# Local attention: next selections and third maxima ahead of scores and values, and identity matmuls into unread banks

## The edit

A helper is added that issues n matmuls of the identity (128 x 128, f16) with the first 512 columns of the masks (f16) into a bank; nothing reads what they write, since the next real matmul there starts its accumulation anew. It is called with 6 behind the front, twice with 4 in each of slots 0 and 1, with 2 ahead of the first maximum of each item from the third on, and with 2 ahead of each value product, all behind the waits that make the bank free. In a slot, the second part of the events (the picks of the next item and the third maximum) and the first half of the scores now stand ahead of the value product. On ScalarE the first half of the exponentials stands ahead of the copy of psO. VectorE's program is the same.

```diff
--- before.py
+++ after.py
@@ -392,6 +392,10 @@
         def bank_of(u):
             return M.ps[:, 5 + u % 3, :]
 
+        def keep_streaming(bank, n):
+            for _ in range(n):
+                nc.tensor.matmul(bank, M.identH[:, :], masks[:, 0, 0:CH], start=True, stop=True)
+
 
         def events_pe(pe, a, e):
             for u in range(a, e):
@@ -422,6 +426,8 @@
                     _, i, j = EVENTS[u]
                     c, n = ITEMS[i]
                     part = slice(j * Q4, (j + 1) * Q4)
+                    if i >= 2:
+                        keep_streaming(bank, 2 if j == 0 else 0)
                     if j == 0:
                         pe.wait_ge(read, AT["pick", i, 1] + 1)
                     for y, t in enumerate(tiles(c)):
@@ -590,6 +596,7 @@
             pe.wait_ge(read, max(AT["v", y] for y, at in enumerate(WITH) if at <= c) + 1)
             if i:
                 pe.wait_ge(o_out, i)
+            keep_streaming(psO, 2)
             for y, t in enumerate(tiles(c)):
                 w, kn = queries(t), keys(t)
                 for j in range(GH):
@@ -610,13 +617,18 @@
                 pe.wait_ge(w_in, 16 * len(loads))
                 pe.wait_ge(padded, 1)
                 events_pe(pe, 0, FRONT)
+                keep_streaming(psO, 6)
                 for s in range(NI + 3):
                     events_pe(pe, CUTS[s][0], CUTS[s][1])
+                    if s < 2:
+                        keep_streaming(psO, 4)
+                    events_pe(pe, CUTS[s][1], CUTS[s][2])
+                    if 0 <= s - 1 < NI:
+                        score(pe, s - 1, 0)
+                    if s < 2:
+                        keep_streaming(psO, 4)
                     if 0 <= s - 2 < NI:
                         values(pe, s - 2)
-                    if 0 <= s - 1 < NI:
-                        score(pe, s - 1, 0)
-                    events_pe(pe, CUTS[s][1], CUTS[s][2])
                     if 0 <= s - 1 < NI:
                         score(pe, s - 1, 1)
                     events_pe(pe, CUTS[s][2], CUTS[s][3])
@@ -627,10 +639,11 @@
                 act.wait_ge(w_in, 16 * len(loads))
                 highs_act(act, 0, FRONT)
                 for s in range(NI + 3):
+                    if 0 <= s - 1 < NI:
+                        exps(act, s - 1, 0)
                     if 0 <= s - 2 < NI:
                         copy_out(act, s - 2)
                     if 0 <= s - 1 < NI:
-                        exps(act, s - 1, 0)
                         exps(act, s - 1, 1)
                     highs_act(act, CUTS[s][0], CUTS[s][3])
 
```

## The computation

```python
def _local_attention(x, w_qkv, b_qkv, w_proj, b_proj):   # x: 1 x 2048 x 128, layer-normalized
    b, n, c = x.shape
    h, hd, w, e = (16, 8, 32, 16)                        # heads, head size, window, extension
    g = n // w
    qkv = (x @ w_qkv.T + b_qkv).reshape(b, n, 3, h, hd).transpose(2, 0, 3, 1, 4)
    q, k, v = (qkv[0], qkv[1], qkv[2])
    qw = q.reshape(b, h, g, w, hd)
    kp, vp = pad(k, e), pad(v, e)                        # e zeros at either end of the tokens
    idx = jnp.arange(g)[:, None] * w + jnp.arange(w + 2 * e)[None, :]
    dots = jnp.einsum('bhgqd,bhgkd->bhgqk', qw, kp[:, :, idx]) * hd ** -0.5
    dots = where(valid, dots, -inf)
    attn = softmax(dots)
    out = jnp.einsum('bhgqk,bhgkd->bhgqd', attn, vp[:, :, idx])
    return out.transpose(...).reshape(b, n, c) @ w_proj.T + b_proj
```

## The kernel as it stood

| | before |
|---|---|
| median of 3 runs | 2202.39 us (2196.37 to 2211.92) |
| the profiled execution | 2196.95 us, span 2195.1 us |
| mean granted TensorE clock in it | 0.869 |
| TensorE (PE) busy over the span | 1929.5 us (88%) |
| VectorE (DVE) busy | 1558.8 us (71%) |
| ScalarE (ACT) busy | 1204.1 us (55%) |
| local attention, from its first matmul | from 28 us to just over 200 us |

### Its profile

The page is one execution under the profiler, slowest core; times in us unless marked ns, Lnnn a source line. Parts: engine busy times, 40 slices in busy tenths (PEclk is TensorE's granted clock), DMA queues, the critical chain, the costliest instruction groups (busy, mean ns, idle before and its releaser), DMA issues. The chain is left out here.

```text
span 2195.1 us, 35568 instructions
## 1 busy us (share of the span) xinstructions
PE 1929.5 (88%) x13775; PEld 809.6 (37%) x13775; DVE 1558.8 (71%) x2761; ACT 1204.1 (55%) x1652; POOL 336.3 (15%) x211
## 2 busy tenths in 40 slices
PE   5996455999999999999999999996999889986897
PEld 2665342333333333333333333333222222224565
DVE  5565976777676767767777777766787898873666
ACT  2232115776676766667766676543345677763222
POOL 2000003331312212222122121003300000000210
PEclk8565777999999999999999999997566899985999
DMA  1000000000000000000000000001000000000000
GB/s 51 2 2 12 0 21 20 1 1 1 1 1 1 1 1 1 1 1 1 1 1 1 1 1 1 1 1 53 1 1 1 1 1 1 1 1 12 19 22 26
DMA packets 11005, 14.76 MB, mean 7 GB/s; under 512 B 2016, under 2 KB 8928, under 8 KB 10336
## 3 DMA queue, kind: packets, MB, share of 16 engines
q1 hardware_dynamic: 10848, 12.61, 1.8%
HBM read 11.56 MB, written 1.05 MB: 6 GB/s over the span
## 5 line engine op out<-in xcount | busy, mean ns | idle before, releaser
L1239 DVE TENSOR_TENSOR ca_acc<-ca_acc,ca_prob 128x1024 f32<-128x1024 f32 x480 | 633.5, 1320 | 90.0 <-ACT ca_prob L1186 56.6
L1186 ACT ACTIVATE ca_prob<-ps,ca_shift 128x1024 f32<-128x1024 f32 x512 | 542.0, 1110 | 154.4 <-PE ps L1119 153.7
L1129 PE MATMUL ps<-ca_prob,ca_v 128*64 128x512 f32 x2048 | 503.4, 613 | 0.0
L1771 ACT ACTIVATE gq_prob<-ps 128x1024 f32<-128x1024 f32 (+3 forms) x320 | 272.2, 896 | 157.4 <-PE ps L1742 84.9
L1111 PE MATMUL ps<-ca_qhh,ca_kT 128*128 128x512 f16 x1024 | 274.3, 387 | 36.7 <-ACT ca_prob L1186 32.2
L1675 DVE TENSOR_REDUCE gq_part<-ps 128x1 f32<-128x512 f32 x384 | 241.0, 683 | 48.2 <-PE ps L1620 46.5
L1620 PE MATMUL ps<-gq_k,gq_qall 32*128 32x512 f16 (+3 forms) x640 | 201.9, 415 | 32.6 <-DVE gq_part L1675 21.1
L1129 PEld LDWEIGHTS ps<-ca_prob,ca_v 128*64 128x64 f32 x2048 | 126.1, 138 | 263.8 <-issue 258.4
L1065 POOL TENSOR_TENSOR ca_rnorm<-ca_norm,ca_minus_half 128x16 f32<-128x16 f32 x32 | 115.2, 3599 | 573.8 <-DVE ca_norm L1037 573.8
L1762 PE MATMUL ps<-gq_prob,gq_v 128*32 128x512 f32 (+3 forms) x1280 | 187.4, 665 | 0.3 <-ACT gq_o L1777 0.2
L1119 PE MATMUL ps<-ca_qlo,ca_kT 64*128 64x512 f16 x1024 | 159.8, 391 | 0.0
(11 more groups left out here) (275 smaller groups left out, 2456.6 us busy)
## 6 DMA issues: line engine op xcount, KB each, us to landing
mx_wgu<-in_mx_wgu SPq DMA_DIRECT2D x8, 256.0 KB, 2.6
ca_w<-in_ca_w SPq DMA_DIRECT2D x1, 1536.0 KB, 5.9
la_masks<-in_la_masks SPq DMA_DIRECT2D x1, 1040.0 KB, 5.1
x<-in_x SPq DMA_DIRECT2D x4, 256.0 KB, 3.5
gq_cos<-in_gq_cos SPq DMA_DIRECT2D x1, 1024.0 KB, 5.2
gq_sin<-in_gq_sin SPq DMA_DIRECT2D x1, 1024.0 KB, 7.0
mx_wd<-in_mx_wd SPq DMA_DIRECT2D x8, 128.0 KB, 2.5
out<-x SPq DMA_DIRECT2D x4, 256.0 KB, 2.3
```

The source lines that it names most:

```text
L1129: last = nc.tensor.matmul(psO[c % 2][j * DH:(j + 1) * DH, :], v[n % 2][:, kt, j * DH:(j + 1) * DH], prob[:, G % HELD, j, :], start=(kt == ...
L1186: nc.scalar.activation(prob[:, G % HELD, :, :], psS[G % 2], ACT.Exp, bias=shift[:, 0:1], scale=1.0 / (K_UP * Q_UP)).then_inc(probs, 1)
L1239: nc.vector.tensor_tensor(a, a, prob[:, G % HELD, :, :], ALU.add).then_inc(added, 1)
L1771: nc.scalar.activation(prob[:, S % HELD, :, a:CH], psS[S % 2][:, :, a:CH], ACT.Exp, scale=SC).then_inc(probs, 1)
```

## Forecast, written ahead of the run

TensorE, at the lower clock for much of the stage, was taken to bound local attention. 52 us from the clock, less 21 us of matmuls with 8 us hidden, net 39, taken as 37: 2165 us, range 2140 to 2212 us.

## Timing with the edit

Faster: a run takes 0.95% less time than it did.

| | before | after |
|---|---|---|
| median of 20 runs each | 2201.0 us (2192.55 to 2214.12) | 2183.55 us (2169.01 to 2199.41) |
| ratio after to before | | 0.9905, 95% interval 0.988 to 0.9929 |
| span of the profiled execution | 2195.1 us | 2171.5 us |
| mean granted clock in it | 0.869 | 0.896 |
| last addition to x in local attention starts at | 206.5 us | 185.4 us |

The median fell by 17.5 us, a little under 1%; 37 us were forecast. Disturbed runs, one of 2605.5 us at a mean clock of 0.666 among them, are left out of every ratio and of the ranges given for changed kernels. A ratio with its interval is a comparison of its own, not the quotient of the two medians (0.992 here). In the traces local attention ends 21.1 us earlier and the span is 23.6 us shorter, so in this pair about nine tenths come from this stage.

What follows compares the result with a forecast made beforehand.

Steps and rivals of the forecast that it cites:

- main mechanism: Local attention: identity matmuls where TensorE otherwise waits, with the clock expected to hold at 1.00 in most slots; 37 us net.
- The clock term: Local attention slots: about 17 of 20 at clock 0.50 would each save 3.1 us at 1.00, 52 us.
- stretches that still fall: Local attention: some stretches still drop to clock 0.50, so the net 39 us was taken as 37 us.
- 17 of 20 slots at 3.1 us each: Local attention: slots now at clock 0.50, one slot taking 9.52 us there and 6.44 us at 1.00; 52 us saved.
- The price of the identity matmuls: TensorE in local attention: 98 matmuls cost 21 us at clock 1.00, of which 8 us fall into existing gaps.
- the other side of the prediction: Local attention: clock stays 0.50, matmuls add 41 us, order gives back about 10; 2233 us. Slower by over 1%: chance 0.14.
- the step that failed: Local attention slots: picks and third maxima moved ahead let VectorE's additions run beside scores and values; no us in the sum.
- a gain of over 1%: Whole kernel: faster by over 1%, chance 0.66, against 0.20 for within 1% and 0.14 for slower by over 1%.

## Review

### Why the prediction had the main mechanism right and the gain twice too large

**The main cause.** The time fell because the identity matmuls inside the slots keep TensorE's clock up in local attention. The granted clock over that stage rose from 0.58 to 0.87, and in the profiled executions the stage ended 21 us earlier; the median of the whole kernel fell by 17.5 us. With all 98 identity matmuls and the old order the kernel took 2161.82 us against 2198.97 (ratio 0.981); with the new order and none of them, 2202.84 us (1.0016), at a clock of 0.53; with the new order and only the 22 at the start, 2198.89 us (1.0003), at 0.55; with the new order and only the 76 in the slots, 2175.99 us (0.9905), as much as the whole change. So the gain is theirs, and it is the ones that come in every slot that carry it.

**What bounds the stage.** The prediction said TensorE at the lower clock, from 24.18 busy us of 25 at 0.50. That held: what raised the clock shortened the stage, and the new order, which was to relieve VectorE's waits, did not.

**The clock term, forecast as 52 us less 2 us for stretches that still fall.** A granted clock of 0.58 over 179 us is 150 us at 0.50; 0.87 over 158 us is 41 us. By the slot that took 9.52 us at 0.50 and 6.44 us at 1.00, a microsecond at 0.50 holds 0.676 us of work at full clock, so the 109 us taken off are worth an estimated 35 us. This term was mis-sized most, by 15 us. The 150 us at 0.50 held only an estimated 49 us to be saved, not 52, since "17 of 20 slots at 3.1 us each" counted the short slots of the last chunk as full ones. And 41 us are still at 0.50, the last chunk from 166 us on and falls early and between, which is 13 us of loss where 2 were allowed.

**The price of the identity matmuls, forecast as 21 us less 8 us hidden.** At 1.00 four of them added 0.42 us to a slot (6.86 against 6.44 us), two fifths of the 1.05 us that they hold TensorE; over the stage, with the old order, the work at full clock grew by an estimated 8 us (138 against 130), which 20 slots at 0.42 us also give. The forecast of 13 us was too high. At 0.50 they cost 1.55 us a slot (9.96 to 11.51 us, both in the new order), near the 1.7 us (4 x 0.42) that the other side of the prediction, the clock staying at 0.50, had put.

**The new order: the step that failed.** The prediction said that VectorE's additions would run beside scores and values, put nothing for it into the sum, and in the case of a clock that stays at 0.50 let it give back 10 us. It costs time. At 1.00 the same slot took 6.26 us with the new order and 5.83 us with the old, both with the identity matmuls: 0.26 us because the first half of the scores no longer runs side by side with a pick on other partitions, and 0.17 us because the pick right behind the turn waits until VectorE has read a bank, where the value product used to fill that time. Where the old order had less overlap to lose, the slot took 7.14 against 7.02 us. At 0.50, without identity matmuls in either, a slot took 8.80 against 8.35 us. Over the stage this is an estimated 6 us of work at full clock (145 against 138); 20 slots at the mean of 0.43 and 0.12 us would be 5.5 us. With neither kernel given identity matmuls, the whole times can't be told apart (ratio 1.0016, 0.9996 to 1.0035). In the two profiled executions the stage took 158 us with the new order and 148 us with the old; 6 of these 10 us are that work and 4 us are 41 instead of 30 us at the lower clock.

**The sum.** 35 us from the clock, less 8 us for the identity matmuls and 6 us for the order, are the 21 us by which the stage ended earlier. That they add up is no proof, since the 8 and the 6 us are what is left of each stage once its time at 0.50 is reckoned in; the slots are the check on them. Against the 37 us forecast the clock term was 15 us too high; the other two errors, 5 us too much for the identity matmuls and nothing for the order's 6 us, cancelled by luck. The prediction took a gain of over 1% for likelier than any other outcome; the measured one lies at that line (0.9905, 0.988 to 0.9929).

**What the two profiles don't show.** By the medians the difference between whole change and identity matmuls alone is larger, ratios of 0.9905 and 0.9811, or about 20 us. The profiled execution of the whole change is the fifth fastest of its 20, that of the identity matmuls alone the slowest of its four. The runs of the whole change went from 2169.01 us at a mean clock of 0.900 to 2199.41 us at 0.878, so the clock holds better in some executions of the same program than in others. The four runs with the old order lay between 2153.9 and 2166.3 us, and the four with the old order but the scores behind the picks between 2161.64 and 2170.22 us; two other kernels with the picks ahead of the values spread as the whole change does (2166.93 to 2199.14 us with only the 76 in the slots, and 2163.01 to 2186.41 us with the scores moved beside the picks). That picks ahead of the value product make the clock less steady fits these, but the kernel before spread by 22 us as well (2192.55 to 2214.12 us), the mean clock is that of all four layers and not of local attention alone, the kernels that did it also had the exponentials ahead of the copy on ScalarE, and four runs each are few: this part is not settled, and picks ahead of the values with ScalarE's old order were not tried. The Trainium skill, page "TensorE: Matmul & The Clock Gate", section "What's actually happening", says that the clock follows how busy the engine has been recently and that the point of change differs from run to run; the spread of these runs, 0.878 to 0.900 in mean clock, is in line with the second. As to the first, the busy share of the profile did not tell the clock: before the change the clock stayed at 0.50 through 25 us in which TensorE was busy for 24.18 us.

**The other side.** The case that the clock stays at 0.50 and the time is 2233 us did not come about. The nearest thing to it is the profiled execution with the identity matmuls in the slots alone, where the clock stayed at 0.50 up to 96 us and the span was 2197.4 us, no better than before.

### What to carry to other kernels

Ask a profile for the granted clock beside the busy share before you look for gaps: a TensorE that is over 90% busy may be so because it runs at half its clock, and then a little streaming that nobody reads can buy more than it costs. How few or how small matmuls would do was not tried. When a change pairs that with a new order of the work, time each alone: here the identity matmuls alone gave 1.9% and the kernel with the new order too 0.95%, though how much of that is the order on TensorE and how much that on ScalarE is open. Before moving small matmuls, look in the timeline for starts that lie closer than their durations; neighbours on different partitions may be running side by side, and a move ends that.

### What the runs showed of the hardware

- TensorE held the lower clock from 55 to 105 us before the change while it was busy 95 to 97% of the time by the profile (24.18 and 23.67 of 25 us), and the higher one at 0.81 and less (3.24 of 4 us busy at 112 to 116 us before the change). Busy share alone did not tell which clock was granted.
- A 32 x 480 f16 matmul on 32 of the partitions 64 to 127 started 0.06 us at 1.00 and 0.08 us at 0.50 after the first of ten 32 x 96 f16 matmuls on partitions 0 to 63; where something else followed those ten, it started 0.32 and 0.51 us after the first.
- With all 98 identity matmuls, the same wait of 1.28 us for la_lo, some 12 us into the stage, was followed by a fall of the clock in the execution with the new order (1.91 us for four of them behind it) and by none in that with the old order (1.03 us). This gap alone did not decide it.
